# Relation attention: the order of value products and weights on TensorE, and three running sums

**Profile.** How to read it: one execution, slowest core, us unless ns; L and a number is a source line. 1 busy time by engine, 2 the same in 40 slices (tenths; PEclk the granted TensorE clock), 3 DMA queues, 4 the chain that set the end, 5 groups by cost and what they waited for, 6 DMA issues and landing times. The chain is left out here.

```text
span 4879.6 us, 70280 instructions
## 1 busy us (share of the span) xinstructions
PE 4127.2 (85%) x21605; PEld 3240.1 (66%) x21605; DVE 2606.4 (53%) x5349; ACT 1549.6 (32%) x3042; POOL 1832.4 (38%) x1628
## 2 busy tenths in 40 slices
PE   4899995974837999799999759996899999989978
PEld 2566563653726777588888648885687767768855
DVE  4588888987248999456665540004333222233354
ACT  0243331111224444356655324442001333310033
POOL 0477773973446777357666302113000000000011
PEclk9999996985968999999999869998999999999989
DMA  2598894830756677567665439994322000032200
GB/s 60 179 284 287 284 290 150 281 113 27 240 167 180 200 207 203 188 178 201 181 178 170 112 119 339 324 322 142 112 75 76 1 1 1 6 89 76 55 15 27
DMA packets 521114, 748.43 MB, mean 153 GB/s; under 512 B 81467, under 2 KB 439872, under 8 KB 520644
## 3 DMA queue, kind: packets, MB, share of 16 engines
q1 hardware_dynamic: 407154, 490.63, 32.8%
q0 software_dynamic: 62656, 189.33, 13.8%
q10 hardware_dynamic: 50960, 64.09, 3.8%
HBM read 526.82 MB, written 217.03 MB: 152 GB/s over the span
## 5 line engine op out<-in xcount | busy, mean ns | idle before, releaser
L2855 PE MATMUL sum_ps<-table_rows,block_weights 128*125 128x256 f32 x2500 | 563.5, 385 | 31.9 <-DMA table_rows<-k_table 31.5
L2855 PEld LDWEIGHTS sum_ps<-table_rows,block_weights 128*125 128x125 f32 x2500 | 464.1, 189 | 131.4 <-issue 64.4
L111 POOL DMA_INDIRECT rows_all<-kv_table,src_of_visit x416 | 447.2, 1075 | 216.3 <-issue 110.3
L2652 POOL TENSOR_TENSOR window_sums<-window_sums,brought_blocks 128x650 f32<-128x650 f32 x320 | 428.5, 1339 | 218.5 <-ACT running_blocks L2662 139.0
L2533 POOL DMA_INDIRECT gathered_rows<-k_table,src_of_chunk x392 | 400.2, 1021 | 147.5 <-issue 113.1
L2770 PE MATMUL sum_ps<-gathered_rows,hit 128*126 x1376 | 355.4, 384 | 28.6 <-SPq L2539 28.3
L2837 DVE TENSOR_TENSOR block_weights<-raw 128x625 f32<-128x625 uint16 x248 | 183.4, 805 | 349.4 <-PE sum_ps L2855 322.8
L2068 DVE TENSOR_TENSOR y<-out_ps,b 128x256 f32<-128x256 f32 x120 | 51.0, 425 | 555.2 <-PE out_ps L1967 549.7
L3355 POOL MEMSET eps<- 125x1 f32 x1 | 0.1, 98 | 915.0 <-POOLq L2797 915.0
L2589 PE MATMUL block_ps<-cell_hot,low_hot 128*128 128x325 bf16 x1280 | 232.0, 304 | 107.8 <-DVE cell_hot L2579 107.8
L2599 ACT ACTIVATE block_copies<-block_ps 128x650 bf16<-128x650 f32 x320 | 227.9, 712 | 295.3 <-PE block_ps L2589 274.2
(11 more groups left out here) (501 smaller groups left out, 8039.3 us busy)
## 6 DMA issues: line engine op xcount, KB each, us to landing
w<-in_L_ffn_W SPq DMA_DIRECT2D x112, 1024.0 KB, 7.4
v_kept<-rows_all SPq DMA_DIRECT2D x104, 512.0 KB, 5.0
v_rows<-v_kept SPq DMA_DIRECT2D x104, 512.0 KB, 4.6
visit_blocks<-block_copies ACTq DMA_DIRECT2D x320, 162.5 KB, 3.3
brought_blocks<-visit_blocks SPq DMA_DIRECT2D x320, 162.5 KB, 3.3
blocks<-running_blocks SPq DMA_DIRECT2D x320, 162.5 KB, 3.5
raw<-blocks SPq DMA_DIRECT2D x250, 162.5 KB, 2.2
w<-in_L_ffn_w SPq DMA_DIRECT2D x64, 256.0 KB, 3.6
```

The lines of the kernel that those rows point to most:

```text
L111: pool.indirect_dma_start(env.ring[:, k % KEPT_RING, i, :], None, env.kv_table, bass.IndirectOffsetOnAxis(env.src_of_visit[:, k * VB + i:k ...
L2652: pool.tensor_tensor(self.totals[:, k % 2, :], self.totals[:, (k - 1) % 2, :], self.brought[:, k % self.BROUGHT, :], ALU.add).then_inc(sel ...
L2855: mm = pe.matmul(sum_ps[0:P, t % banks, 0:D], weights[0:k, t % floats, h, :], rows[0:k, h, :], start=h == 0, stop=h == BH - 1)
```

**Starting point.**

- time, median of 3 (lowest, highest): 4864.45 us (4858.76, 4866.6)
- profiled execution, its span: 4881.41 us, 4879.6 us
- TensorE busy (matmul): 4127.2 us, 85%
- VectorE, ScalarE, GpSimd busy: 2606.4, 1549.6, 1832.4 us
- the attention phase in the trace: about 2065 to 2715 us
- TensorE busy in 2300 to 2500 us: 185.23 us, granted clock 0.98
- VectorE, ScalarE, GpSimd busy there: 122.90, 121.07, 140.07 us

**Computes.**

```python
transformed = einsum('ni,rio->rno', x, W) + b[:, None, :]
agg = zeros((N_REL, num_nodes, D_OUT)).at[edge_types, dst].add(transformed[edge_types, src])
qkv = transpose(agg, (1, 0, 2)) @ in_proj_w.T + in_proj_b      # 6 relations, 4 heads of 64
scores = einsum('nrhd,nshd->nhrs', q, k) / np.sqrt(hd)
probs = softmax(scores, axis=-1)
attn = einsum('nhrs,nshd->nrhd', probs, v)
attended = attn @ attn_out_w.T + attn_out_b
aggregated_output = attended.mean(axis=1)
```

**Modification.** On TensorE the first two value products of a group go ahead of `weigh`; the third goes behind the first comparison of the next group. The running sums get three buffers in place of two. The scores get a tile of their own, outside the carved space. ScalarE keeps 13 places per group for copies of running sums: one goes from between the first two copies of projections, and around the last two copies and the copy of the weights they stand otherwise.

```diff
 class RunningBlocks:
-    BROUGHT, COPIES = 4, 5
+    BROUGHT, COPIES, TOTALS = 4, 5, 3
...
-            if k >= 2:
-                pool.wait_ge(self.copied, k - 1)
+            if k >= self.TOTALS:
+                pool.wait_ge(self.copied, k - self.TOTALS + 1)
...
-            pool.tensor_tensor(self.totals[:, k % 2, :], self.totals[:, (k - 1) % 2, :], self.brought[:, k % self.BROUGHT, :],
+            pool.tensor_tensor(self.totals[:, k % self.TOTALS, :], self.totals[:, (k - 1) % self.TOTALS, :], self.brought[:, k % self.BROUGHT, :],
                                ALU.add).then_inc(self.summed, 1)
...
-        running = RunningBlocks(env, st, ph, carve(2 * BX))
-        score = carve(PAIRS * 2 * HEADS * R6).rearrange("p (g s) -> p g s", s=R6)
+        running = RunningBlocks(env, st, ph, carve(RunningBlocks.TOTALS * BX))
...
+        score = sb(env, st, "score", [WR, PAIRS * 2 * HEADS, R6])
...
 # TensorE
+                compare(0, 0)
                 for g in range(NS):
                     for p in range(PAIRS):
-                        compare(g, p)
+                        if p > 0:
+                            compare(g, p)
+                        elif g > 0:
+                            values(g - 1, 2)
                         if g + 1 < NS:
                             project(g + 1, 2 * p)
                             project(g + 1, 2 * p + 1)
...
                     if g + 1 < NS:
                         project(g + 1, 6)
                         project(g + 1, 7)
+                    for i in range(2):
+                        values(g, i)
                     weigh(g)
-                    for i in range(3):
-                        values(g, i)
+                    if g + 1 < NS:
+                        compare(g + 1, 0)
+                values(NS - 1, 2)
 # ScalarE
                         for q in (2 * p, 2 * p + 1):
                             if g + 1 < NS:
                                 copy_projected(g + 1, q)
-                            running.scalar(act)
+                            if q > 0:
+                                running.scalar(act)
...
                     for q in (6, 7):
                         if g + 1 < NS:
                             copy_projected(g + 1, q)
+                    for _ in range(2):
                         running.scalar(act)
                     copy_weights(g)
-                    running.scalar(act)
+                    for _ in range(2):
+                        running.scalar(act)
```

More of the change, by code:

```diff
@@ L2620, in __init__ @@
         self.copies = sb(env, st, "running_blocks", [128, self.COPIES, BX], U16)
-        self.totals = totals.rearrange("p (two n) -> p two n", two=2)
+        self.totals = totals.rearrange("p (s n) -> p s n", s=self.TOTALS)
         self.emptied, self.summed, self.copied = [ph.sem() for _ in range(3)]
@@ L2643, in gpsimd @@
     def gpsimd(self, pool):
-        pool.memset(self.totals[:, 1, :], 0.0).then_inc(self.emptied, 1)
+        pool.memset(self.totals[:, self.TOTALS - 1, :], 0.0).then_inc(self.emptied, 1)
         pool.wait_ge(self.emptied, 1)
@@ L2661, in scalar @@
             act.wait_ge(self.stored[k % self.COPIES], 16 * (k // self.COPIES))
-        act.activation(self.copies[:, k % self.COPIES, :], self.totals[:, k % 2, :], ACT.Copy).then_inc(self.copied, 1)
+        act.activation(self.copies[:, k % self.COPIES, :], self.totals[:, k % self.TOTALS, :], ACT.Copy).then_inc(self.copied, 1)
         self.next = k + 1
```

**Effect.** Run time went up by 0.88%.

The changed kernel takes 4912.65 us (median of 5 runs, 4901.48 to 4918.92) where the kernel before takes 4866.6 us (5 runs): ratio 1.0088, 95% interval 1.0068 to 1.0109, so 46 us (0.9%) slower, and clear of the noise. The profiled execution has a span of 4910.8 us and a granted clock of 0.917 (before 4879.6 us and 0.918).

The account below looks back on a forecast made before the run. TensorE was taken to bound relation attention's 25 groups of about 24.8 us. 41 us gained less about 18 us of new waits gave 23; allowing for overlap with slack, 26 came off 4864.5: 4838 us, range 4820 to 4857.

Parts of the forecast that it names:

- the wait for the weights: Relation attention: TensorE's one wait per group, for VectorE's softmax chain; two value products fill it, so 41 us can go.
- The wait of 2.23 us: Relation attention: VectorE's softmax chain ends 2.23 us after a group's last projection, given as 41.0 us over 24 groups.
- the third value product would wait: TensorE's third product needs the first one's bank, freed by VectorE's 0.69 us product: 0.3 to 0.5 us a group.
- the mask would come late: Next group's mask, behind VectorE's third mixing, ends after 6.4 us; TensorE has work for 6.0: another 0.4 us.
- a third running sum would mostly move slack: GpSimd's running sums take 19.5 us a group, leaving 5 us slack; a third buffer mostly moves slack, not the end.
- ScalarE late with the weights: Two running copies delay ScalarE's weights copy: 1.8 us more wait every group, about 4872 us; slower overall had chance 0.05.
- The sum itself: Attention over 24 groups: 41 us gained less about 18 us of new waits gives 23; 26 us was taken off.

**Why the prediction was wrong.**

The forecast was 4838 us, 26 us faster; measured were 4912.65 us, 46 us slower. In a group TensorE places the weights, and some work later its second comparison of the next group needs a mask from VectorE. In between VectorE must do three mixings, each a product and two additions, and then the mask. That order of VectorE is the same before and after. The main cause of the loss is that the change takes two value products out of TensorE's work between these two points, so that this chain now ends last, and that the chain is 3 us longer than the prediction took it to be, because its additions collide with GpSimd's running sums.

- TensorE's work from the end of the placing to the second comparison is 10.4 us before and 6.0 us after, on the mean of 24 passages in the traces. VectorE's chain, from the copied weights to the mask's end, is 9.6 and 9.5 us; before, part of it was waiting for value products, and now none of it is.
- So TensorE waits 94.3 us ahead of its comparisons for the mask, where it had waited 11.0 us.
- With the mask moved between the first and the second mixing, and nothing else changed, the kernel took 4840.05 us.
- With GpSimd's sums cut to a tenth of their columns in the new order, the chain was 6.5 us and the wait 24.1 us, and the new order was no slower than the old one with the same short sums (4804.36 against 4810.34 us).

The steps of the prediction, one by one:

- That the wait for the weights would go, 41 us over 24 groups: right. It was 44.6 us over all 25 and is 0.0. (The wait of 2.23 us that the prediction gave for a group was that of one group; 41.0 over 24 is 1.7.)
- That the third value product would wait 0.3 to 0.5 us a group for its bank: too much. That wait is 1.0 us in all, as the comparison ahead of it ends when the first mixing's product does (2339.71 and 2339.58 us in the group shown by the timeline).
- That the mask would come late by 0.4 us a group, about 10 us in all: this is the step that failed. The wait was named and put in the right place, and TensorE's work ahead of it was right, 6.0 us. But its size is 94.3 us, 3.8 a group. The sum took the two additions of a mixing at their free time, 0.9 us, and let the whole chain end 6.4 us after the first mixing begins. So it does when GpSimd's sums are short (in one group from 2308.22 to 2314.68 us, 6.46 us), and even then TensorE waits 1.0 us a group (24.1 us in all). With full sums the additions take 897 ns each, not 429: six of them add 6 x 0.47 = 2.8 us a group, 70 us in all, and 94.3 less 24.1 is 70.2. The trace before already had one pair of additions at 1.90 us beside pairs of 0.88.
- That a third running sum would mostly move slack: wrong under the new order. With two sums in the new order the kernel took 4878.53 us, 34 us less, with additions of 774 ns. With three, GpSimd's sums meet more of the additions, 113 of 150 where it was 94. In the old order three sums, with the scores in a tile of their own, made the kernel faster (4855.0 us, ratio 0.9963): TensorE had 9.8 us of work there ahead of the mask's need.
- The way in which it was said to end slower, ScalarE late with the weights: not what happened. The copy of the weights starts 0.03 us after the placing ends in the group shown by the timeline (2338.66 against 2338.63), and ScalarE had been waiting for it. Its price was also summed wrongly: 1.8 us in each of 24 groups is 43 us, which on 4838 gives 4881 and not 4872 us.
- The sum itself gave 23 us, and 26 were taken off; no run shows a reason for the other 3.

How much of this is waiting and how much is TensorE being slower, from the first placing of weights to the last, in us:

| | stretch | TensorE busy | waits | mean granted clock |
|---|---|---|---|---|
| kernel before | 612.5 | 558.6 | 53.9 | 0.95 |
| changed kernel | 656.5 | 562.2 | 94.3 | 0.93 |
| changed, mask after the first mixing | 591.0 | 535.1 | 55.9 | 0.97 |
| changed, short sums | 549.7 | 525.6 | 24.1 | 0.99 |
| before, short sums | 552.7 | 532.0 | 20.7 | 0.99 |

Against the kernel before, the loss is nearly all waiting. But a wait removed also gave back busy time of the same matmuls: the short sums took 70.2 us of waits and 36.6 us of busy time off the changed kernel, at a clock of 0.99 for 0.93. And the kernel with the mask moved waits 2 us more than the kernel before; its gain over it is busy time, 23.5 us. That it lands at 4840.05 us, beside the forecast of 4838, is therefore chance and not the forecast's mechanism.

The collisions fit the Trainium skill, page "SBUF — State Buffer", section "Who interferes with whom". It says that a VectorE instruction with two inputs in SBUF contends with a GpSimd instruction that reads SBUF. It also says that the ports they share are an exclusive lock, and that the order of issue decides which of the two is blocked. The traces agree: in the changed kernel 100 of the 150 additions, with both inputs in SBUF, started inside a running sum, and 99 of these ended 0.28 us behind the end of that sum. The additions that met no sum took 425 ns. The mask (1201 ns) and the mixing's product (692 ns), each with one input in PSUM, take the same in the changed kernel with full sums and with short ones.

What stays open: ScalarE's new places for the running copies were never undone alone. In the run with three sums in the old order the scores' tile changed too. And how much of the busy time given back is clock alone was not separated.

**What to carry to other kernels.**

Before work is moved ahead of a wait on one engine, ask what that work had been covering behind it: here two value products had hidden a chain of VectorE that could not start before the weights were placed. Cost such a chain with the durations it has while its neighbours run (a group whose mean is far above its least is the sign), and ask whether a deeper buffer for another engine lets that engine run exactly there. A cheap mend to try is the order of the waiting engine: moving one mask was worth 72.6 us here, more than the whole change had hoped for.

**What the runs showed of the hardware.**

- VectorE's additions of 126x256 took 427 to 429 ns on the mean beside sums of 0.3 us, and 606 to 984 ns beside sums of 1.34 to 1.40 us. One that started inside a GpSimd sum ended 0.28 us behind the sum's end, and so took up to 1.61 us in the changed kernel. GpSimd's sums were stretched much less, from 1339 ns on the mean to 1389 in the changed kernel.
- The same product of 126x144 took 308, 453, 567, 900, 1186 or 1235 ns on the mean in seven kernels, and 308 in both that had short sums. In the old order, three running sums and a tile for the scores took it from 1235 to 453 ns and so halved a wait that they were not aimed at.
- TensorE's granted clock was 0.50 right behind a wait of 4.61 us. In the kernel before it was 0.50 from 2365 to 2368 us, though TensorE had worked without a gap since a wait of 1.67 us that ended at 2362.35; behind a wait of 2.23 us that ended at 2338.02 it stayed at 1.00 until 2345 us at least.
